# Edge matmuls of a whole block ahead of its mask matmuls, in the second layer of a two-layer graph attention

## What was changed

In a whole block TensorE used to wait for the mask, and then to alternate between a matmul over the edges and one over the mask. Now it waits for the block's edges, issues all 64 matmuls over the edges, then waits for the mask and issues all 64 over the mask. At the start of a pass the wait for each bank moves to the edge matmuls. The wait for the split values comes first. Lean blocks keep their order.

```diff
+                if c * JB % QT == 0:
+                    pe.wait_ge(split_ready, split_count(s, c * JB // QT))
+                pos, edges = mask[g % MASKS], edge[g % EDGES]
+                def mask_of(buffer, i, t):
+                    at_col = ((i // (STRIP // P)) * JB + t) * STRIP + i % (STRIP // P) * P
+                    return buffer[:, at_col:at_col + P].bitcast(FP8)
+
+                if g not in lean:
+                    pe.wait_ge(edge_in[g % EDGES], 16 * (g // EDGES + 1))
+                    for i in range(IT):
+                        b, within = divmod(i, per_bank)
+                        if c == 0 and within == 0 and p:
+                            pe.wait_ge(bank_out, (p - 1) * BANKS + b + 1)
+                        at_col = within * 2 * C + C
+                        for t in range(JB):
+                            j = c * JB + t
+                            nc.tensor.matmul(banks[b][:, at_col:at_col + C], mask_of(edges, i, t),
+                                             L.values[:, s, j, C:2 * C],
+                                             start=j == 0 and within == 0, stop=False,
+                                             skip_group_check=True)
                 pe.wait_ge(pos_ready, g + 1)
                 if g in lean:
                     pe.wait_ge(neg_ready, lean_before(g) + 1)
-                if c * JB % QT == 0:
-                    pe.wait_ge(split_ready, split_count(s, c * JB // QT))
-                pos, edges = mask[g % MASKS], edge[g % EDGES]
                 for i in range(IT):
                     b, within = divmod(i, per_bank)
-                    if c == 0 and within == 0 and p:
+                    if c == 0 and within == 0 and p and g in lean:
                         pe.wait_ge(bank_out, (p - 1) * BANKS + b + 1)
...
                         else:
-                            nc.tensor.matmul(banks[b][:, below_at:below_at + C], lhs(edges),
-                                             both[:, C:2 * C], start=begin and within == 0,
-                                             stop=False, skip_group_check=True)
-                            last = nc.tensor.matmul(banks[b][:, above_at:below_at + C], lhs(pos),
-                                                    both[:, 0:2 * C], start=False, stop=end,
-                                                    skip_group_check=True)
+                            last = nc.tensor.matmul(banks[b][:, above_at:below_at + C],
+                                                    mask_of(pos, i, t), both[:, 0:2 * C],
+                                                    start=False, stop=end, skip_group_check=True)
```

More of the change, by code:

```diff
@@ L1070, in _ @@
                         j = c * JB + t
-                        at_col = ((i // (STRIP // P)) * JB + t) * STRIP + i % (STRIP // P) * P
                         begin, end = j == 0, j == tiles - 1
                         both = L.values[:, s, j, :]
-                        lhs = lambda m: m[:, at_col:at_col + P].bitcast(FP8)
                         if g in lean:
-                            nc.tensor.matmul(banks[b][:, above_at:below_at], lhs(pos),
+                            nc.tensor.matmul(banks[b][:, above_at:below_at], mask_of(pos, i, t),
                                              both[:, 0:C], start=begin and within == 0, stop=end,
                                              skip_group_check=True)
-                            last = nc.tensor.matmul(banks[b][:, below_at:below_at + C], lhs(neg),
-                                                    both[:, C:2 * C], start=False, stop=end,
-                                                    skip_group_check=True)
-                        else:
-                            nc.tensor.matmul(banks[b][:, below_at:below_at + C], lhs(edges),
-                                             both[:, C:2 * C], start=begin and within == 0,
-                                             stop=False, skip_group_check=True)
-                            last = nc.tensor.matmul(banks[b][:, above_at:below_at + C], lhs(pos),
-                                                    both[:, 0:2 * C], start=False, stop=end,
-                                                    skip_group_check=True)
+                            last = nc.tensor.matmul(banks[b][:, below_at:below_at + C],
+                                                    mask_of(neg, i, t), both[:, C:2 * C],
+                                                    start=False, stop=end, skip_group_check=True)
+                        else:
+                            last = nc.tensor.matmul(banks[b][:, above_at:below_at + C],
+                                                    mask_of(pos, i, t), both[:, 0:2 * C],
+                                                    start=False, stop=end, skip_group_check=True)
                     if i == IT - 1:
```

## The program it belongs to

```python
x = _layernorm(x + _L0_gnn_ref(adj, x, Ws, a))       # one head, D = 128
x = _layernorm(x + _L1_gnn_ref(x, adj, W, attn_src, attn_dst))

def _L1_gnn_ref(x, adj, W, attn_src, attn_dst):      # H = 4, HEAD_DIM = 32
    h = (x @ W.T).reshape(n, H, HEAD_DIM)
    e = e_src[:, None, :] + e_dst[None, :, :]        # sums of h * attn_src, h * attn_dst
    e = leaky_relu(e, negative_slope=0.2)
    e = where((adj == 0)[:, :, None], -inf, e)
    alpha = softmax(e, axis=1)
    out = einsum('ijh,jhd->ihd', alpha, h)
    return out.reshape(n, -1)
```

## Baseline

| | |
|---|---|
| median of 3 executions | 2555.56 us (2554.6 to 2559.21) |
| profiled execution | 2557.17 us, span 2555.4 us |
| granted TensorE clock, mean over the span | 0.976 |
| TensorE matmul busy | 2380.4 us (93%) |
| VectorE busy | 2237.0 us (88%) |
| ScalarE busy | 2144.8 us (84%) |

### Its profile

One profiled execution on the slowest core, in us unless ns is written; L12 is line 12 of the kernel. 1 busy time (PEld: TensorE's weight loads), 2 busy tenths in 40 slices (PEclk: granted clock), 3 DMA queues, 4 the chain that ended last, 5 costly groups with the idle time before them and its releaser, 6 DMA issues.

```text
span 2555.4 us, 104645 instructions
## 1 busy us (share of the span) xinstructions
PE 2380.4 (93%) x49481; PEld 2365.5 (93%) x49481; DVE 2237.0 (88%) x2243; ACT 2144.8 (84%) x1643; POOL 39.3 (2%) x25
## 2 busy tenths in 40 slices
PE   4999999999999999669999999999999999988986
PEld 4999999999999999569999999999999999988986
DVE  7998888887878787589999999899989999898896
ACT  6998888888888888289999989989988999878783
POOL 0000000000000000000000000000000000000000
PEclk7999999999999999789999999999999999999998
DMA  6999999999999999356775676676666666756653
GB/s 231 335 340 347 367 345 363 362 353 366 350 356 342 365 349 356 91 181 210 225 224 197 212 225 218 204 226 210 209 202 223 223 210 198 237 192 221 218 179 122
DMA packets 296301, 663.56 MB, mean 260 GB/s; under 512 B 59520, under 2 KB 93120, under 8 KB 261056
## 3 DMA queue, kind: packets, MB, share of 16 engines
q1 hardware_dynamic: 295872, 656.88, 73.2%
HBM read 578.03 MB, written 78.81 MB: 257 GB/s over the span
## 4 chain that ended last, share of the span: by engine, by line
PE 31%; ACT 10%; DVE 9%; issue 6%; DMA 0%; POOL 0%; POOLq 0%; DVEq 0%
PE l_bank L1086 16%; ACT l_mask L881 9%; PE l_bank L1083 9%; DVE l_mask L961 3%; PE l_bank L1076 3%; PE l_bank L1079 3%; DVE l_mask L952 3%; DVE l_neg L969 1%; ACT l_low L901 1%; DVE l_sums L988 1%; ACT l_values L892 0%; DVE l_stats L1002 0%; DVE l_rest L942 0%; ACT l_values L887 0%; DVE l_sums L989 0%
## 5 line engine op out<-in xcount | busy, mean ns | idle before, releaser
L881 ACT ACTIVATE l_mask<-l_s_rows,l_t_neg 128x2048 int8<-128x2048 f32 x640 | 1228.3, 1997 | 104.6 <-PE l_bank L1086 83.8
L1083 PE MATMUL l_bank<-l_values,l_edge 128*128 128x66 f16 x12288 | 1093.4, 193 | 51.0 <-DVE l_sums L979 20.7
L1083 PEld LDWEIGHTS l_bank<-l_values,l_edge 128*128 128x128 fp8e4 x12288 | 1081.5, 96 | 42.2 <-DVE l_mask L961 37.8
L1086 PEld LDWEIGHTS l_bank<-l_values,l_mask 128*128 128x128 fp8e4 x12288 | 1084.0, 97 | 16.8 <-issue 16.8
L1086 PE MATMUL l_bank<-l_values,l_mask 128*128 128x132 f16 x12288 | 1095.8, 219 | 3.6 <-issue 3.6
L694 PE MATMUL l_bank<-l_values,l_mask 128*128 128x129 f16 x8192 | 969.1, 221 | 37.6 <-DVE l_neg L577 27.0
L694 PE MATMUL l_bank<-l_values,l_neg 128*128 128x129 f16 x8192 | 968.8, 221 | 0.0
L694 PEld LDWEIGHTS l_bank<-l_values,l_mask 128*128 128x128 fp8e3 (+1 forms) x8192 | 640.9, 98 | 42.1 <-DVE l_neg L577 30.6
L961 DVE SCALAR_TENSOR_TENSOR l_mask<-l_mask,l_edge 128x2048 int32<-128x2048 int32 x256 | 586.0, 2289 | 98.8 <-ACT l_mask L881 69.1
L481 ACT ACTIVATE l_mask<-l_s_rows,l_t_neg 128x1024 int8<-128x1024 f32 x512 | 546.0, 1138 | 136.9 <-PE l_bank L694 136.8
L694 PEld LDWEIGHTS l_bank<-l_values,l_neg 128*128 128x128 fp8e3 (+1 forms) x8192 | 647.0, 98 | 0.0
(11 more groups left out here) (82 smaller groups left out, 631.5 us busy)
## 6 DMA issues: line engine op xcount, KB each, us to landing
l_adj_sb<-adj SPq DMA_DIRECT2D x128, 2048.0 KB, 9.7
l_edge<-edge_bytes SPq DMA_DIRECT2D x256, 1024.0 KB, 5.3
edge_bytes<-l_next_edge SPq DMA_DIRECT2D x128, 512.0 KB, 3.9
l_s_rows<-score_rows SPq DMA_DIRECT2D x16, 1024.0 KB, 9.0
l_feat_t<-x_t SPq DMA_DIRECT2D x8, 512.0 KB, 6.8
l_s_rows<-score_rows SPq DMA_DIRECT2D x8, 512.0 KB, 10.8
l_x_sb<-x SPq DMA_DIRECT2D x8, 512.0 KB, 11.5
x<-l_x_sb SPq DMA_DIRECT2D x8, 512.0 KB, 12.0
```

The source lines that it names most:

```text
L881: last = nc.scalar.activation(tile_of(mask[g % MASKS], t), row_of(p), ACT.Sign, bias=bias_of(g, t), scale=-1.0)
L1083: nc.tensor.matmul(banks[b][:, below_at:below_at + C], lhs(edges), both[:, C:2 * C], start=begin and within == 0, stop=False, skip_group_c ...
L1086: last = nc.tensor.matmul(banks[b][:, above_at:below_at + C], lhs(pos), both[:, 0:2 * C], start=False, stop=end, skip_group_check=True)
```

## Measured

The edit cost 1.0% of the run time.

The changed kernel takes 2583.41 us (median of 4, 2578.82 to 2588.44), the kernel before 2555.08 us (median of 4): a ratio of 1.0103, 95% interval 1.0087 to 1.0118. It is slower by 28 us.

A forecast was written before the change was run, and what follows sets the result against it. TensorE was taken to set the second layer's pace, so only its gaps and matmul rate count: 2555.6 - 12 (gaps) + 4 (drain) - 4 (rate) = 2544 us, with a range from 2520 to 2588 us.

The forecast's parts named there:

- The 14.8 us of idle time ahead of whole blocks can be hidden by starting the edge matmuls early: Second layer, whole blocks: edge matmuls run before the mask is there, hiding most of 14.8 us idle; 12 us won.
- The drain costs 0.6 us at each change of pass, half of it absorbed: At 15 changes of pass edge matmuls ask for bank 4 sooner: 9 us lost, half absorbed, so 4 us.
- Edge matmuls at 32 ns and mask matmuls at 55 ns; perhaps a nanosecond a pair is won: Whole blocks of the second layer: phases at 32 and 55 ns, perhaps a nanosecond a pair less, 4 us won.
- The rival named: Second layer: 12,288 matmuls of 132 columns lose 4 ns each, 49 us, about 2590 us; chance one in five.

## Looking back

### Why the prediction was wrong

The forecast was 2544 us, 12 us faster; the kernel became 28 us slower, 2583.4 us, inside the stated range of 2520 to 2588 us but on the other side of no change. Slower by over 0.2% had been given a chance of 0.28.

**Main cause.** The change puts the fast half of a whole block in front: 64 matmuls of 66 columns, 30 ns apart, where the mixed order averages 44 ns. TensorE then comes early to things that run by a timing of their own, stands there, and doesn't get the time back in the slow half. With both phases kept and only their order turned round, the slow mask phase first, the kernel took 2553.9 us, 0.28% under the kernel before, though each block computes as slowly as with the change (5.667 and 5.671 us; 5.626 before). Two such meetings were priced one by one, each as a difference of two ratios and so to some 6 us:

- The drain at a change of pass. VectorE frees banks 0 to 3, does a comparison, and frees banks 4 to 7. The edge phase uses up four banks in 0.97 us, and stood ahead of bank 4 for 13.7 us in all. With the old order in the first block of each pass alone, 12.8 us of the time came back (2572.9 us).
- The program. TensorE's instructions arrive in pieces of 16 KB, and at some ends of a piece TensorE ran dry: 23.0 us before, 39.2 us with the change, first blocks left out. With the old order also in five more blocks of a pass, where those gaps lie, another 11.8 us came back (2560.5 us), of which by estimate 3.6 us is rate (80 blocks at 0.045 us). That left the kernel 0.07% over the kernel before, within the noise.

**"The 14.8 us of idle time ahead of whole blocks can be hidden by starting the edge matmuls early": 12 us.** This is the step that failed. The profile's list of waits put 14.8 us, in 16 waits, down to "issue", that is to nothing the profile shows, and I took it for the wait for the mask. The timeline has all 16 in the middle of whole blocks, behind matmul 54 to 98 of 128, each 1.4 to 1.6 us behind the end of a piece of program: it is the wait for instructions. Ahead of whole blocks other than the first of a pass there was no gap at all; from the last matmul of one block to the first of the next it took at most 57 ns. So there was nothing to hide, and the two phases with the wait for the mask put back on top were as slow as with the early start (ratio 1.0103 both times). What the fast phase did to these waits instead was to add 16.2 us to them.

**"The drain costs 0.6 us at each change of pass, half of it absorbed": 4 us.** The mechanism was right, the size was not. The stall was 0.9 us a pass (13.7 us over 15), and nothing shows that half of it was absorbed: putting the old order back in these blocks gave 12.8 us of time by the medians, and 7.8 us in the two profiled executions.

**"Edge matmuls at 32 ns and mask matmuls at 55 ns; perhaps a nanosecond a pair is won": 4 us won.** They run at 30.2 and 58.3 ns, and undisturbed blocks became 0.045 us longer, 8.6 us over 192 blocks. The split of the pair into 32 and 55 ns was taken by subtracting the pace of a lean block from a pair. But the pace depends on more than the number of columns: 66 columns come every 31.7 ns in a lean block and every 30.2 ns in an edge phase. Runs of four edge and four mask matmuls in turn, which carry this term alone, cost 0.18%, 4.6 us. With the two kinds alternating, but the edge matmuls eight pieces ahead, a block still took 5.656 us; so the loss is not only that of a kind following itself, and its cause stays open.

**The rival named: mask matmuls at 59 ns as in the first layer, 49 us.** The pace came out (58.3 ns), the sum did not, because the edge matmuls got faster by nearly as much. The total near its 2590 us is a coincidence: this term was about 9 us of it.

**What was left out: the supply of instructions.** It stood in the profile as "issue", and the forecast gave it no term. The Trainium skill, page "Runtime: NRT & Kernel Launch", section "Instruction fetch mechanics", says that engines refill in 16 KiB blocks while running and that crossing a boundary is mostly hidden. The size agrees with the trace (387 packets, 6.34 MB, 16.4 KB each); the hiding held only in part here, with 23 us of waits before and 39 us after.

**How the gap comes about, as far as shown.** In block 8 of pass 7 the piece in question started on the queue 1.93 us into the block in the kernel before and 2.03 us with the change, took 1.09 and 1.04 us, and TensorE went on 4.6 us into the block both times. What changed is when TensorE had used up what it held: 3.7 us into the block in the mixed order, 3.2 us with the fast phase first. With the slow phase first it was 4.4 us (64 mask matmuls from 1763.86, 22 edge matmuls from 1767.60) and TensorE went on after 5.0 us, so the gap was the smallest of the three. What sets the moment at which a piece is asked for was not tried, nor why block 8, in which a load of row scores is also issued, is the worst. A rival for the lateness itself stands untested: other transfers kept the core's 16 DMA engines full (101.7% of their time by the profile) while this piece was under way, and may have delayed it; no run had lighter traffic.

### What to carry to other kernels

When equal work is put in another order, look at its speed over time, not only at its sum: a fast stretch just ahead of a resource with its own timing (a bank being drained, the next piece of the program) turns into idle time that the slow stretch doesn't pay back. If two phases are wanted, put the slow one first. An "issue" wait isn't a wait for data: find its place in the timeline before booking it as something that an earlier start can hide, and see whether it stays at one count of instructions from pass to pass.

### What the runs showed of the hardware

- At a granted clock of 1.00 (2.4 GHz) matmuls of one kind in a row come every 30.2 ns (66 columns) and 58.3 ns (132 columns). Alternating on the same tile of values, a pair takes 87.9 ns (5.626 us over 64 pairs), 0.6 to 0.7 ns less than the sum; alternating eight pieces apart it takes 88.4 ns (5.656 us). Matmuls of 66 columns in a lean block come every 31.7 ns.
- TensorE can outrun its supply of instructions with matmuls this short: distances of 0.2 to 1.8 us between starts before and up to 2.3 us with the change, in up to four and up to five of the sixteen blocks of a pass. In all eight traces TensorE went on 1.2 to 1.7 us behind the end of a 16 KB piece on the DMA queue.
